# The final pass over tokens in pieces over 96 partitions instead of 124

### What is the reference?

```python
wts, sel = jax.lax.top_k(logits, TOPK)          # TOPK = 2, E = 8 experts
...
res = jnp.zeros_like(h2)
for e in range(E):
    he = jax.nn.gelu(h2 @ w1[e] + b1[e], approximate=False)
    res = res + cw[:, e:e + 1] * (he @ w2[e] + b2[e])
return x + res.reshape(B, S, D)
```

### What does the change do?

The final pass uses 96 partitions of 31 consecutive rows, in four pieces of 8, 8, 8 and 7 rows. The buffers have room for 8 rows each. The order of DMAs, adds and waits is the same, and so are all bytes moved.

```diff
-LP, CJ = 124, 6
-NP_ = B * S // (LP * CJ)
+LP = 96
+PIECES = (8, 8, 8, 7)
+NP_ = len(PIECES)
+assert sum(PIECES) * LP == B * S
...
-        last_r, last_ya = sb("last_r", [LP, NP_, CJ, D]), sb("last_ya", [LP, NP_, CJ, D])
-        last_yb = sb("last_yb", [LP, 2, CJ, D])
+        last_r, last_ya = (sb(f"last_{n}", [LP, NP_, max(PIECES), D]) for n in ("r", "ya"))
+        last_yb = sb("last_yb", [LP, 2, max(PIECES), D])
...
             def pieces(a, k):
-                return a.rearrange("(p j) d -> p j d", p=LP)[:, k * CJ:(k + 1) * CJ, :]
+                first = sum(PIECES[:k])
+                return a.rearrange("(p j) d -> p j d", p=LP)[:, first:first + PIECES[k], :]
...
             for k in range(NP_):
-                sp.dma_start(last_r[:, k], pieces(r_d, k)).then_inc(s[f"r_loaded{k}"], 16)
+                sp.dma_start(last_r[:, k, 0:PIECES[k]], pieces(r_d, k)).then_inc(s[f"r_loaded{k}"], 16)
...
             for k in range(NP_):
-                sp.dma_start(last_ya[:, k], pieces(y_d[0:B * S, :], k)).then_inc(s[f"ya_loaded{k}"], 16)
+                sp.dma_start(last_ya[:, k, 0:PIECES[k]], pieces(y_d[0:B * S, :], k)).then_inc(s[f"ya_loaded{k}"], 16)
                 at_least(sp, s["last_out"], k - 1)
-                sp.dma_start(last_yb[:, k % 2], pieces(y_d[B * S:SLOTS, :], k)).then_inc(s[f"yb_loaded{k % 2}"], 16)
+                sp.dma_start(last_yb[:, k % 2, 0:PIECES[k]], pieces(y_d[B * S:SLOTS, :], k)).then_inc(s[f"yb_loaded{k % 2}"], 16)
             for k in range(NP_):
                 sp.wait_ge(s["last_out"], k + 1)
-                sp.dma_start(pieces(out.rearrange("b s d -> (b s) d"), k), last_ya[:, k]).then_inc(s["out_stored"], 16)
+                sp.dma_start(pieces(out.rearrange("b s d -> (b s) d"), k), last_ya[:, k, 0:PIECES[k]]).then_inc(s["out_stored"], 16)
...
             for k in range(NP_):
                 dve.wait_ge(s[f"r_loaded{k}"], 16)
                 dve.wait_ge(s[f"ya_loaded{k}"], 16)
-                dve.tensor_tensor(last_ya[:, k], last_ya[:, k], last_r[:, k], ALU.add).then_inc(s["last_chain"], 1)
+                have = slice(0, PIECES[k])
+                dve.tensor_tensor(last_ya[:, k, have], last_ya[:, k, have], last_r[:, k, have], ALU.add).then_inc(s["last_chain"], 1)
                 dve.wait_ge(s["last_chain"], k + 1)
                 dve.wait_ge(s[f"yb_loaded{k % 2}"], 16 * (k // 2 + 1))
-                dve.tensor_tensor(last_ya[:, k], last_ya[:, k], last_yb[:, k % 2], ALU.add).then_inc(s["last_out"], 1)
+                dve.tensor_tensor(last_ya[:, k, have], last_ya[:, k, have], last_yb[:, k % 2, have], ALU.add).then_inc(s["last_out"], 1)
```

### What did one profiled run look like?

One profiled execution on the slowest core, in us unless ns is written; L12 is line 12 of the kernel. 1 busy time (PEld: TensorE's weight loads), 2 busy tenths in 40 slices (PEclk: granted clock), 3 DMA queues, 4 the chain that ended last, 5 costly groups with the idle time before them and its releaser, 6 DMA issues.

```text
span 1358.6 us, 24107 instructions
## 1 busy us (share of the span) xinstructions
PE 1124.4 (83%) x7685; PEld 1010.1 (74%) x7685; DVE 757.8 (56%) x2073; ACT 518.1 (38%) x1099; POOL 475.8 (35%) x482
## 2 busy tenths in 40 slices
PE   1777999998998998999999998969258999999500
PEld 1656997986986986987987986848158999999500
DVE  4286546657667576565666646674424555555311
ACT  0433555444454454453454444423022333333100
POOL 5460224327337346346336327345311111111100
PEclk9877999998999898896996989976579999999855
DMA  8401000000000000000000000000285111111222
GB/s 179 93 23 49 3 9 1 1 18 18 1 18 19 1 18 18 0 18 18 0 18 18 0 10 18 1 9 18 55 205 144 39 41 41 41 40 39 91 104 101
DMA packets 63200, 52.19 MB, mean 38 GB/s; under 512 B 28879, under 2 KB 57028, under 8 KB 63125
## 3 DMA queue, kind: packets, MB, share of 16 engines
q1 hardware_dynamic: 42259, 35.90, 9.6%
q0 software_dynamic: 11024, 12.83, 3.6%
q10 hardware_dynamic: 9842, 2.57, 1.1%
HBM read 32.69 MB, written 18.48 MB: 38 GB/s over the span
## 4 chain that ended last, share of the span: by engine, by line
PE 40%; issue 17%; POOL 12%; DMA 8%; DVE 3%; ACT 1%; SPq 1%; POOLq 0%; DVEq 0%
PE bank L1557 10%; PE bank L1569 7%; PE bank L1505 5%; POOL score L736 5%; POOL xs_d L746 4%; DMA last_yb<-y_d 3%; PE bank L1525 3%; PE bank L1377 3%; PE bank L1492 3%; PE bank L1423 2%; DMA r_d<-h_keep 2%; PE bank L1414 2%; POOL k2bd L762 2%; DMA y_d<-y_row,xt 2%; PE bank L1528 1%
## 5 line engine op out<-in xcount | busy, mean ns | idle before, releaser
L736 POOL TENSOR_TENSOR score<-score,smax 96x384 f32<-96x384 f32 x192 | 158.2, 827 | 198.4 <-DVE smax L1176 196.7
L1505 PE MATMUL bank<-v,eT 96*96 96x65 f32 (+1 forms) x1536 | 169.4, 251 | 0.0
L1505 PEld LDWEIGHTS bank<-v,eT 96*96 96x96 f32 x1536 | 162.9, 181 | 0.9
L1557 PE MATMUL bank<-xT,w_now 96*128 96x128 f32 (+1 forms) x1296 | 156.0, 277 | 3.2 <-DVE w_now L478 1.8
L1557 PEld LDWEIGHTS bank<-xT,w_now 96*128 96x128 f32 (+1 forms) x1296 | 154.2, 193 | 3.9 <-DVE xT L1267 3.9
L923 ACT COPY eT<-bank 96x384 f32<-96x384 f32 x192 | 91.0, 474 | 169.0 <-PE bank L1492 166.8
L796 POOL DMA_INDIRECT y_d<-y_row,xt x54 | 51.7, 957 | 240.7 <-DVE y_row L1290 240.7
L1492 PEld LDWEIGHTS bank<-ident,score 96*96 96x96 f32 x768 | 82.5, 135 | 69.9 <-ACT score L927 47.4
L1492 PE MATMUL bank<-ident,score 96*96 96x96 f32 x768 | 105.6, 264 | 25.8 <-ACT score L927 25.5
L1569 PE MATMUL bank<-w_now,hidT 128*128 128x192 f32 x648 | 115.5, 329 | 0.0
L927 ACT ACTIVATE score<-score 96x384 f32<-96x384 f32 x192 | 100.2, 522 | 26.8 <-POOL score L736 26.5
(11 more groups left out here) (239 smaller groups left out, 2121.4 us busy)
## 6 DMA issues: line engine op xcount, KB each, us to landing
experts_w<-in_L_ffn_w SPq DMA_DIRECT2D x16, 576.0 KB
xt<-xs_d SPq DMA_DIRECT2D x54, 97.0 KB, 1.9
r_d<-h_keep SPq DMA_DIRECT2D x8, 279.0 KB
last_r<-r_d SPq DMA_DIRECT2D x4, 558.0 KB
last_ya<-y_d SPq DMA_DIRECT2D x4, 558.0 KB
last_yb<-y_d SPq DMA_DIRECT2D x4, 558.0 KB
out<-last_ya SPq DMA_DIRECT2D x4, 558.0 KB
txt_d<-txt_h SPq DMA_DIRECT2D x22, 84.0 KB, 1.7
```

Of the source, the lines that this page charges most:

```text
L736: pool.tensor_tensor(score[:, at], score[:, at], smax[:, at].unsqueeze(2).broadcast_to([SL, UH, SL]), ALU.subtract).then_inc(s["shifted"], 1)
L1505: ins = pe.matmul(z_bank[k % 2][0:SL, h * w:(h + 1) * w], eT[:, k % 2, h * SL:(h + 1) * SL], v[:, g, u * UH + h, :], start=True, stop=True)
L1557: ins = pe.matmul(banks[2 + h][:, j * 128:(j + 1) * 128], w1_now[0:HALF + c, p % 2, c, first:first + 128], xT[0:HALF + c, p % 2, c, :], st ...
```

### How long did it take before?

| | |
|---|---|
| time, median of 3 runs | 1375.0 us (1373.43 to 1377.39) |
| span of the profiled execution | 1358.6 us |
| TensorE matmul busy | 1124.4 us (83%) |
| VectorE busy | 757.8 us (56%) |
| ScalarE busy | 518.1 us (38%) |
| GpSimd busy | 475.8 us (35%) |
| DMA on the chain that ended last | 8% |

### What was predicted before the run?

The prediction took DMA on four of 16 engines to bound the tail; with all 16, the end is 1284.0 - 3.4 + 21.5 = 1302 us, 56 us less, so 1319 us. It said 1321 us, with 1315 to 1333.

### Faster or slower?

The edit saved 3.4% of the run time.

The changed kernel takes 1323.62 us (median of 4 runs, 1316.5 to 1331.75) against 1375.97 us (median of 4, 1373.43 to 1377.39): ratio 0.966, 95% interval 0.961 to 0.972. That is 52 us less.

A forecast was written before the change was run, and what follows sets the result against it.

The forecast's parts named there:

- What bounds the tail: From the last expert tiles on: DMA on four of 16 engines sets the end, sixteen transfers taking about 88 us.
- The new tail: After the y stores are in: first load about 3.5 us, eight DVE adds 14.0, last store about 4, together 21.5 us.
- The slower alternative: Final pass at only 240 to 284 GB/s: twelve transfers take about 26 us, end 10 to 14 us later, near 1331.
- The y stores: Before the loads of y: last y store, 5.69 us beside queued residual loads against a median of 2.3, 3.4 us earlier.
- The sum: Whole kernel: end of the span from 1358.6 to about 1302 us, 56 us less, so a time of 1319 us.

### Why was the prediction right, and where its terms missed?

The main cause of the outcome is shown: the final pass had been confined to four of the 16 DMA engines, and the change put it on all of them. Before, the DMA share of the tail was 0.25 at 104 GB/s; after, it was 1.02 at 257 to 415 GB/s, and the stretch from the last matmul to the end fell from 81.4 to 30.6 us. That is 50.8 us, against 52 measured between the medians (1375.97 to 1323.62 us, ratio 0.966, interval 0.961 to 0.972). Two kernels isolate it. With 93 partitions, which three engines divide evenly, and the same 6144 B packets as the changed kernel, the share was 0.19, a transfer took 7.3 us and the kernel 1399.3 us, against 1368.9 us for the kernel before run beside it (ratio 1.020, 1.012 to 1.028). With the 124 partitions, packets and adds of before and only each transfer issued as 112 + 12 partitions, the kernel took 1318.0 us, a ratio of 0.963 to the same 1368.9 us (0.955 to 0.971). So neither packet length nor the 96-partition layout did it.

The rule by which the engines follow from the partitions is stated by the Trainium skill, page "DMA: Bandwidth & Descriptors", section "Why a DMA increments its semaphore by 16 and not by 1": the DMA takes the largest k up to 16 that divides the slowest dimension of both sides. The traces agree for each count tried: shares of 0.25 for 124 partitions, 0.19 for 93, about 1 for 96 and 0.76 for loads issued as 72 and 24.

Step by step:

- **What bounds the tail.** The prediction read a DMA share of 0.25 with every compute engine nearly idle as four engines at work, and 124 = 4 x 31 as the reason. The two kernels above bear this out. One reading beside it was off: it has the loads of the expert weights on 97 partitions among others, but the kernel loads them over 96 and 128 (and a bias row on one); 97 is the shape of their on-chip copy.
- **The new tail.** It forecast 21.5 us from the first load of y to the end; it was 25.4. The term that was mis-sized is the load: each of the 16 engines was to keep the 26 GB/s that it has when only four run. Loads ran at 257 GB/s, 16 per engine, and a piece took 2.29 us rather than 1.4. That put the adds back behind DMA: the prediction took VectorE for the limit, 14.0 us for eight adds; six took 1.75 us and two 1.55, 13.6 us in all, but waits of mostly 0.5 us between them made it 16.6 us (1300.63 to 1317.23). The first load, too, took 4.9 us to arrive and not 3.5, a term for which the prediction gave no row. Together these are the 3.9 us. The stores held the forecast rate: 415 GB/s is 26 per engine, and the last one was in 4.0 us after the last add.
- **The slower alternative.** The prediction gave 1331 us for the case that full use brings only 240 to 284 GB/s. The loads did run at such a rate, but the stores did not, and an add of 1.75 us hides most of a load of 2.29. So the slow loads cost some 4 us and not 10 to 14.
- **The y stores.** It forecast that they would be in 3.4 us earlier, once the residual loads no longer crowd them. Counted from the last matmul it was 1.7 us (6.9 to 5.2). The last store itself did land in 2.32 us and not 5.69, but it was issued 1.6 us later. What the prediction left out is that the residual loads, at full rate, meet an earlier y store: they fill the 16 engines (share 0.90 and 1.01 in the 10 us behind their issue), and a y store issued 1.3 us after the first of them took 10.1 us. VectorE waited 2.33 us for it. With the residual loads issued earlier, at expert tiles 4 to 7, the last store still took 2.31 us and the stretch fell to 3.5 us (one run).
- **The sum.** Forecast 56 us (56.5 before rounding), shown by the trace 50.8: 3.9 too much for the tail and 1.7 for the y stores. The estimate of 1321 us, which leaned a little to the cautious side, came out 2.6 us below the measured 1323.6. That closeness has some luck in it, since runs of one and the same kernel spread by up to 19 us here (1359.6 to 1378.7 for the kernel before). Against the 1368.9 us that these later runs have as their median, the gain would be 45 us and not 52.

The chain of the changed kernel shows the crowded y store:

```profile
1281.29 10.11 DMA y_d<-y_row,xt
1291.45 0.05 issue
1291.50 0.33 DVE y_row L1293
1291.83 0.27 issue
1292.10 0.96 POOL y_d L799
...
1293.39 2.32 DMA y_d<-y_row,xt
```

### What carries over to other kernels?

When a stage is all DMA, divide its DMA share by 1/16 and ask whether that number divides the partition count: a constant 0.25 or 0.19 was here a transfer confined to four or three engines, and another partition count, or two transfers such as 112 + 12, put the rest to work. Size the gain by the rate seen with all engines at work in the same direction, not by the rate per engine of a confined transfer, and check what takes over, here loads and adds nearly level. Transfers that become faster also become a burst, so move those that aren't urgent away from the last latency-bound stores.

### What did the runs show that was not expected?

- With 16 engines busy, loads from DRAM moved 257 to 266 GB/s and stores to it 415 GB/s, at shares of 1.02 to 1.04 for the loads and 1.02 for the stores of the changed kernel. The rate of the stores is from stretches of 2 us; in the three other kernels with fast stores it was 372 to 419 GB/s at shares of 0.96 to 1.01. Per engine the loads made 26 GB/s on three or four engines, 18 on twelve, 16 to 17 on sixteen. So the loss grows with the engines at work, and total rate still rises (217 to 257). What limits the loads was not found out.
- The Trainium skill, page "SBUF — State Buffer", section "Door 1: The DMA port swizzle", lets the rate depend on how many ports the partitions reach, 27.2 GB/s each, with partitions 0 to 63 on eight of the 16 ports. For 96 partitions an estimate from it is 8 x 27.2 x 96/64 = 326 GB/s. Stores at 415 GB/s lie above it, so there the trace does not agree and the measurement decides. Loads at 257 GB/s stay below it, which this limit alone does not explain.
- The two profiled executions were already 14 us apart when attention ended, after the same work, with granted clocks of 0.94 and 0.90 in the same 300 us of it. Two profiled spans alone would have shown 37 us of a gain of 51.
